# Extra context rows worked in three depths, and their queries spread over heads by VectorE in the second cross attention

## The edit

The stage of the extra context rows becomes three deep. While pair i attends, the queries of pair i + 1 and the norm of pair i + 2 are made, and pair i - 1 goes through the output projection. The first pairs' norms move into the last pair of the self attention. The four loops over pairs are written out. The spreading of the queries over heads leaves this stage: GpSimd copies the transposed queries into the last head's place of `Qall`, and in the second cross attention VectorE multiplies them into the other seven places and then masks the last in place, once per batch, one slot before the batch's first scores. The turn's maxima are transposed and reduced earlier in their slot.

```diff
+DCA_ROWS = ((2, 0), (0, D))
...
+def pair(i):
+    return range(i * G, (i + 1) * G) if i < NT // G else None
...
+                if t == 0:
+                    wait(pe, dve_q1m, b)
...
                         keys_1T(*tile_at(first, u, KEY + 2)[:2])
+                    if X == 1 and turn is not None:
+                        maxima_T(1, turn)
...
                         scores_1(*score[:2])
-                    if turn is not None:
-                        maxima_T(X, turn)
+                    if X == 0 and turn is not None:
+                        maxima_T(0, turn)
...
             def dca_queries(js):
-                norm_T(js, 4 * NT)
                 for g, j in enumerate(js):
                     wait(pe, act_xT, 4 * NT + j)
                     wait(pe, act_q1, j - G)
...
                     front_1([j + G for j in js], False)
                 else:
+                    norm_T(range(G), 4 * NT)
                     dca_queries(range(G))
                 self_probabilities_T(js, NT, lambda j: (act_e, NT + j))
                 self_weighted(js, NT)
+                if not more:
+                    norm_T(range(G, 2 * G), 4 * NT)
                 context_out(js, NT, SA, wo1, None)
                 if not more:
                     dca_queries_T(range(G))
@@ -1059,13 +1073,12 @@
                 tiles(i, True)
             tiles(NT // G - 1, False)
-            def tiles(i, more):
-                js = [i * G + g for g in range(G)]
+            def dca_scores(js):
...
-                    wait(pe, dve_x, 4 * NT + j - G)
+                    wait(pe, dve_x, 4 * NT + (j if j < G else j - 2 * G) - G)
...
-                if more:
-                    dca_queries([j + G for j in js])
+            def dca_rows(js):
+                for g, j in enumerate(js):
+                    project([DCA.cT[:, g, k] for k in range(KC)], [wo_x1[:, k, :] for k in range(KC)], 2, DCA_ROWS[g][0],
+                            ready=(act_cT, 2 * NT + j), first=DCA_ROWS[g][1])
+            def dca_probabilities_T(js):
...
-                context_out(js, 2 * NT, DCA, wo_x1, 2)
-                if more:
-                    dca_queries_T([j + G for j in js])
-            for i in range(NT // G - 1):
-                tiles(i, True)
-            tiles(NT // G - 1, False)
-            wait(pe, dve_q1m, NT - 1)
+            def dca_context_T(js):
+                for g, j in enumerate(js):
+                    wait(pe, dve_cx, 2 * NT + j)
+                    for k in range(KC):
+                        ins = pe.transpose(PS[:, S_BANKS[g][1], k * P:(k + 1) * P], DCA.cx[:, g, k * P:(k + 1) * P], ident[:, :])
+                    ins.then_inc(pe_cT.sem, 1)
+            for i in range(NT // G):
+                js, after = pair(i), pair(i + 1)
+                if after:
+                    dca_queries(after)
+                dca_scores(js)
+                if i > 0:
+                    dca_rows(pair(i - 1))
+                dca_probabilities_T(js)
+                if pair(i + 2):
+                    if i > 0:
+                        wait(pe, dve_x, 4 * NT + js[0] - 1)
+                    norm_T(pair(i + 2), 4 * NT)
+                dca_weighted(js)
+                dca_context_T(js)
+                if after:
+                    dca_queries_T(after)
+            dca_rows(js)
...
-                    wait(act, dve_q1m, j - G)
+                    wait(act, pool_q1m, j - G)
...
+            for i in range(NT // G):
+                js, after = pair(i), pair(i + 1)
+                if after:
+                    dca_query_squares(after)
...
-                if more:
-                    dca_query_squares(after)
+                if pair(i + 2):
+                    norm_T(pair(i + 2), 4 * NT)
                 context_out(js, 2 * NT, DCA, bvcol)
-                if more:
+                if after:
                     dca_queries_T(after)
-            with loop(act, 0, NT // G - 1) as i:
-                tiles(i, True)
-            tiles(NT // G - 1, False)
...
+            def norm(js, L, J):
+                norm_stats(js, L, J)
+                norm_rows(js, L)
...
+            def masked_queries_1(b):
+                q = Qall[:, b].rearrange("p m (h s) -> p m h s", h=HM)
+                last = q[:, :, HM - 1, :]
+                dve.tensor_tensor(q[:, :, 0:HM - 1, :], last.unsqueeze(2).broadcast_to([P, 2, HM - 1, S]),
+                                  hmask[:, 0:HM - 1].unsqueeze(1).unsqueeze(3).broadcast_to([P, 2, HM - 1, S]), ALU.mult)\
+                   .then_inc(dve_q1m.sem, 1)
+                dve.wait_ge(dve_q1m.sem, dve_q1m.done(b) - 1)
+                dve.tensor_scalar(last, last, hmask[:, HM - 1:HM], None, ALU.mult).then_inc(dve_q1m.sem, 1)
...
+                    if X == 1 and batch_at(first, u, SCORE - 1) is not None:
+                        masked_queries_1(batch_at(first, u, SCORE - 1))
...
+                    if X == 1 and turn is not None:
+                        maxima(B + turn)
...
-                    dca_query_sums(range(G))
+                    norm_stats(range(G, 2 * G), 4 * NT, 4 * NT)
+                    dca_query_bias(range(G))
+                    for j in range(G):
+                        dca_query_sum(j, j)
+                    norm_rows(range(G, 2 * G), 4 * NT)
                 normal_context(js, NT, SA)
                 if not more:
-                    dca_normal_queries(range(G))
                     dve.wait_ge(act_kd, 4)
                     dca_masked_keys(range(G))
+                    for j in range(G):
+                        dca_normal_query(j, j)
                 add_rows(js, 3 * NT, banks=(3, 6))
...
-            def tiles(i, more):
-                js = [i * G + g for g in range(G)]
-                after = [j + G for j in js]
-                if more:
-                    norm(after, 4 * NT, 4 * NT)
-                less_largest(js, 2 * NT, DCA, lambda g: PS[:, S_BANKS[g][0], 0:H * NDCA].rearrange("p (m z) -> p m z", m=KC), DCA.mx,
-                             lambda g: DCA.Z[:, g, :].rearrange("p (m h t) -> p m h t", m=KC, h=HM))
-                if more:
-                    dca_query_sums(after)
+            def dca_less_largest(g, j):
+                s = PS[:, S_BANKS[g][0], 0:H * NDCA].rearrange("p (m h t) -> p m h t", m=KC, h=HM)
+                wait(dve, pe_s, 2 * NT + j)
+                top_of = DCA.mx[:, g, :].rearrange("p (m h) -> p m h", m=KC)
+                dve.tensor_reduce(top_of, s, AX.X, ALU.max).then_inc(dve_mx.sem, 1)
+                wait(dve, dve_mx, NT + j)
+                dve.tensor_tensor(DCA.Z[:, g, :].rearrange("p (m h t) -> p m h t", m=KC, h=HM), s,
+                                  top_of.unsqueeze(3).broadcast_to([P, KC, HM, NDCA]), ALU.subtract).then_inc(dve_z.sem, 1)
+            def dca_add_rows(js):
+                add_rows(js, 4 * NT, banks=[bank for bank, _ in DCA_ROWS], first=[first for _, first in DCA_ROWS])
+            for i in range(NT // G):
+                js, after, next_but_one = pair(i), pair(i + 1), pair(i + 2)
+                if next_but_one:
+                    norm_stats(next_but_one, 4 * NT, 4 * NT)
+                if after:
+                    dca_query_bias(after)
+                if next_but_one:
+                    norm_rows(next_but_one, 4 * NT)
+                for g, j in enumerate(js):
+                    if after:
+                        dca_query_sum(g, after[g])
+                    dca_less_largest(g, j)
+                if i > 0:
+                    dca_add_rows(pair(i - 1))
+                if after:
+                    dca_masked_keys(after)
+                    dca_normal_query(0, after[0])
                 normal_context(js, 2 * NT, DCA)
-                for g, j in enumerate(js):
-                    wait(dve, act_q1, j)
-                    for m in range(KC):
-                        dve.tensor_tensor(Qall[:, bass.ds(2 * j, 2), m].rearrange("p b (h s) -> p b h s", h=HM),
-                                          DCA.qT[:, g, m, 0:R].rearrange("p (b s) -> p b s", b=2).unsqueeze(2)
-                                          .broadcast_to([P, 2, HM, S]),
-                                          hmask[:, :].unsqueeze(1).unsqueeze(3).broadcast_to([P, 2, HM, S]), ALU.mult)\
-                           .then_inc(dve_q1m.sem, 1)
-                if more:
-                    dca_normal_queries(after)
-                    dca_masked_keys(after)
-                add_rows(js, 4 * NT, banks=(3, 6))
-            with loop(dve, 0, NT // G - 1) as i:
-                tiles(i, True)
-            tiles(NT // G - 1, False)
+                if after:
+                    dca_normal_query(1, after[1])
+            dca_add_rows(js)
             dve.wait_ge(pool_init, 14)
+            wait(dve, pool_q1m, NT - 1)
             cross_attention(1)
             dve.wait_ge(sp_xs, 32)
             with loop(dve, 0, NT // G) as i:
...
-            with loop(pool, 0, NT // G) as i:
```

(82 more changed lines are left out.)

## What the kernel has to compute

```python
b, s1, _ = x.shape
y_dca = y[:, -DCA:, :]
y_main = y[:, :-DCA, :]
kv_dca = (y_dca @ Wkv_dca + bkv_dca).reshape(b, DCA, 2, H, HD)
k_dca = _ln(kv_dca[:, :, 0], kn_dca_w, kn_dca_b)
v_dca = kv_dca[:, :, 1]
q = _ln((x @ Wq + bq).reshape(b, s1, H, HD), qn_w, qn_b)      # x is normalised by the caller
k = _ln(kv[..., :HD], kn_w, kn_b)                             # kv: y_main @ Wk, Wv, with biases
v = kv[..., HD:]
ctx = _attn(qT, k.transpose(0, 2, 1, 3), v.transpose(0, 2, 1, 3))
ctx_dca = _attn(qT, k_dca.transpose(0, 2, 1, 3), v_dca.transpose(0, 2, 1, 3))
ctx = ctx + DCA_WEIGHT * ctx_dca
return ctx @ Wo + bo
```

## Where the time went without the edit

| what | before |
|---|---|
| time, median of 3 runs | 2656.95 us (2656.66 to 2662.8) |
| profiled execution, own time | 2656.5 us |
| its span in the trace | 2654.7 us |
| busy, of the span: TensorE / VectorE / ScalarE / GpSimd | 92% / 75% / 62% / 67% |
| chain that ended last: TensorE / VectorE / issue / ScalarE / GpSimd | 71% / 13% / 7% / 6% / 2% |
| granted TensorE clock, mean | 0.971 |

### Its profile

One profiled execution on the slowest core, in us unless ns is written; L12 is line 12 of the kernel. 1 busy time (PEld: TensorE's weight loads), 2 busy tenths in 40 slices (PEclk: granted clock), 3 DMA queues, 4 the chain that ended last, 5 costly groups with the idle time before them and its releaser, 6 DMA issues.

```text
span 2654.7 us, 54321 instructions
## 1 busy us (share of the span) xinstructions
PE 2444.4 (92%) x16666; PEld 1683.1 (63%) x16666; DVE 1984.7 (75%) x2994; ACT 1655.7 (62%) x4993; POOL 1787.5 (67%) x963
## 2 busy tenths in 40 slices
PE   6898999999999999999998888699999999998798
PEld 5566767777777777777775666455555555555555
DVE  4365898888888888888887466568787787877554
ACT  3334776767666676667763223279888888888411
POOL 1044798888888888888883112398888888888200
PEclk9699999999999999999999899699999999999899
DMA  4001000000000000000001200100000000000200
GB/s 146 0 32 36 13 24 18 24 22 21 23 20 23 20 24 19 25 23 20 19 10 37 74 8 1 32 21 19 19 17 19 16 19 17 19 19 2 75 4 11
DMA packets 51919, 65.82 MB, mean 25 GB/s; under 512 B 4900, under 2 KB 48360, under 8 KB 50280
## 3 DMA queue, kind: packets, MB, share of 16 engines
q1 hardware_dynamic: 51656, 62.53, 7.9%
HBM read 58.58 MB, written 3.93 MB: 24 GB/s over the span
## 4 chain that ended last, share of the span: by engine, by line
PE 71%; DVE 13%; issue 7%; ACT 6%; POOL 2%; DMA 1%; DVEq 1%; SPq 0%; ACTq 0%; POOLq 0%
PE PS L761 10%; PE PS L798 8%; PE PS L690 8%; PE PS L692 8%; PE PS L691 8%; PE PS L574 5%; PE PS L823 3%; PE PS L1140 3%; PE PS L777 3%; PE PS L752 2%; PE PS L903 2%; DVE big L1735 2%; DVE ssr L1695 2%; PE PS L743 2%; DVE big L1707 1%
## 5 line engine op out<-in xcount | busy, mean ns | idle before, releaser
L2245 POOL TENSOR_TENSOR rkr<-ssr,nhalf 125x16 f32<-125x16 f32 x192 | 655.3, 3428 | 100.6 <-DVE ssr L1787 100.4
L2228 POOL TENSOR_TENSOR rkr<-vek,nhalf 125x16 f32<-125x16 f32 x192 | 613.3, 3194 | 17.7 <-issue 1.8
L690 PE MATMUL PS<-w_hi,c_hi 128*125 128x512 f32 x960 | 488.9, 509 | 22.2 <-ACT mdiag L1281 7.6
L1695 DVE TENSOR_REDUCE ssr<-big 125x4 f32<-125x512 f32 x448 | 295.9, 681 | 157.2 <-ACT big L1275 154.3
L692 PE MATMUL PS<-w_hi,c_lo 128*125 128x512 f32 x960 | 380.4, 396 | 0.0
L691 PE MATMUL PS<-w_lo,c_hi 128*125 128x512 f32 x960 | 380.3, 396 | 0.0
L1275 ACT ACTIVATE big<-PS 125x512 f32<-125x512 f32 x448 | 272.8, 614 | 96.0 <-DVE ssr L1695 94.7
L761 PE MATMUL PS<-big,keyT 128*125 (+3 forms) x768 | 326.5, 548 | 0.2 <-ACT big L1310 0.2
L1281 ACT ACTIVATE xT<-PS 125x128 f32<-125x128 f32 x640 | 180.8, 282 | 232.5 <-PE PS L692 231.6
L1724 DVE TENSOR_TENSOR big<-big 125x896 f32<-125x896 f32 (+1 forms) x264 | 289.5, 1096 | 15.0 <-ACT big L1310 10.2
L1338 ACT ACTIVATE big<-big 125x896 f32<-125x896 f32 (+1 forms) x288 | 275.4, 958 | 6.2 <-DVE big L1804 5.8
(11 more groups left out here) (291 smaller groups left out, 5168.1 us busy)
## 6 DMA issues: line engine op xcount, KB each, us to landing
big<-in_ctxT_dram SPq DMA_DIRECT2D x128, 187.5 KB, 2.4
big<-in_ctx_dram SPq DMA_DIRECT2D x64, 187.5 KB
big<-in_w_dram SPq DMA_DIRECT2D x1, 2560.0 KB, 9.8
big<-in_wq_x_dram SPq DMA_DIRECT2D x1, 2048.0 KB, 8.0
big<-in_wo_x_dram SPq DMA_DIRECT2D x1, 2048.0 KB, 16.9
vo_out<-vo SPq DMA_DIRECT2D x1, 2048.0 KB, 6.2
big<-in_factors_dram SPq DMA_DIRECT2D x1, 2048.0 KB, 8.8
vo<-vo_out SPq DMA_DIRECT2D x4, 448.0 KB, 3.9
```

Source lines behind the costliest of these rows:

```text
L690: pe.matmul(out, l_hi, r_hi, start=True, stop=False)
L1695: dve.tensor_reduce(ssr[0:CR, t % 2, 4 * n:4 * n + 4], sqr[0:CR, (sum(SUMS[:t]) + i) % 2, :].rearrange("p (h d) -> p h d", h=4), AX.X, ALU ...
L2228: pool.tensor_tensor(rkr[0:CR, t % 6, :], vek[0:CR, t % 2, :], nhalf[0:CR, 0:H], ALU.pow)\
L2245: pool.tensor_tensor(rkr[0:n_rows, t % 6, :], ssr[0:n_rows, t % 2, :], nhalf[0:n_rows, 0:H], ALU.pow)\
```

## Forecast, written ahead of the run

It took a serial chain per pair to bound the extra-rows stage and a nearly full TensorE the second cross attention. A gain of 16 to 17 us against a 15 us loss nets about -2 us: 2655 us, range 2643 to 2666.

## On the chip

Change in run time: -0.34%.

The changed kernel takes 2651.3 us in the median of 9 runs, where the kernel before takes 2657.01 us in 9 runs beside it. The ratio is 0.9966, with a 95% interval of 0.9953 to 0.998. That is 9 us faster by the ratio, a little more than 0.3%, inside the forecast range and on its faster side; the two medians differ by 5.7 us. The profiled execution took 2649.63 us, with a span of 2645.4 us.

A forecast was written before the change was run, and what follows sets the result against it.

The forecast's parts named there:

- within 0.3%: Whole kernel: the time stays within 0.3% of the kernel before; chance 0.60, against 0.24 for faster and 0.16 for slower.
- two large terms that nearly cancel: Stage of the extra context rows gains 16 to 17 us; second cross attention loses 15 us; net about -2 us.
- Before, a pair is one serial chain with its whole attention in it.: Extra context rows, old order: norm, queries, two GpSimd powers and attention follow one another, 20.08 us from add to add.
- A loop of queries, squares and two powers remains: Extra context rows, new order: 14 to 15 us a pair; three pairs gain some 5.5 us each, 16 to 17 us.
- the two surcharges: Extra context rows: TensorE's halved clock at times and the projection ahead of the probabilities keep a pair from 13 us.
- The projection, ahead of the probabilities, holds a pair up.: Extra context rows: the output projection's new place helps keep a pair at 14 to 15 us instead of 13.
- Taking four multiplies off VectorE in the stage: Extra context rows: four 896-wide multiplies per pair, 1.08 us each, leave VectorE.
- The last pair gains nothing.: Last pair of the extra context rows: without queries to prepare, it gains nothing.
- The masking stalls TensorE for nearly all of its 1.2 us: Second cross attention, slot before the turn: about 1.2 us of spreading per batch meets 0.05 us of slack before TensorE's transposes.
- The earlier maxima: Second cross attention: transposing and reducing the turn's maxima earlier gives back about 0.15 us.
- Fifteen batches lose.: Second cross attention: fifteen batches at about 1.0 us lose 15 us; the first batch's masking fills idle time.
- The strongest way to the other side: Extra context rows: low-clock projection delays context and second query normalisation; 18 us a pair, only 6 us gained, about 2666 us.

## Afterwards

### Why the prediction was nearly right in its time, and where its steps missed

The prediction gave 2655 us, 2643 to 2666, with "within 0.3%" likeliest. The kernel takes 2651.3 us, ratio 0.9966 (0.9953 to 0.998), which is just beyond that class, with an interval that reaches into it; "faster" had a chance of 0.24. The plan of two large terms that nearly cancel was right. The first came out at its forecast size by two errors that offset each other, the second at about half of its size, and the sum at -9 us instead of -2.

The main cause of the outcome: the stage of the extra context rows became 17.3 us shorter (93.38 to 76.11 us), and the masking moved into the second cross attention gave 8.45 us of it back (781.45 to 789.90 us). Another 2.4 us went outside the traced span (4.2 us instead of 1.8 us in every execution). That the stage's 17.3 us meet the forecast 16 to 17 us is luck: three pairs gained 22.8 us and the start of the stage lost 5.5 us.

- *Before, a pair is one serial chain with its whole attention in it.* The first half was right. The chain of the kernel before goes over the norm, the queries, the squares, GpSimd's two powers, the masked keys and the adds; the pair's attention runs beside it.
- *A loop of queries, squares and two powers remains, 14 to 15 us a pair, as the lower clock at times and the projection keep it from 13; three pairs gain 16 to 17 us.* The loop became shorter as said, and its price was the mis-sized term. Three pairs went from 60.41 to 37.59 us, 12.5 us a pair, so they gained 22.8 us. Neither of the two surcharges appeared. The first pair, with no projection in it, took 12.88 us at a granted clock of 0.73; the second, with a projection, took 11.86 us at a granted clock of 1.00, with TensorE busy 9.87 of 11.80 us. The clock had been carried over from the stage before (0.79, busy 26 of 40 us).
- *The projection, ahead of the probabilities, holds a pair up.* It stands in the chain of the second pair for 3.33 us, but the path over GpSimd's second power ends there within 0.05 us of the same time, so it can have cost little. The old place costs more: with the projection put back to the pair's own end the stage took 87.84 instead of 76.11 us, as its 6.06 us then stand between the normalised queries and their transposes.
- *Taking four multiplies off VectorE in the stage* had no price of its own in the sum. With the three depths kept and the multiplies back behind the context, the stage took 89.29 us, 13.2 us more than after the change. With the new spreading in the old order, it took 89.03 us, 4.4 us less than before. The three depths alone gave 4.1 us and the lighter VectorE alone 4.4 us; both together gave 17.3 us. In the old order the multiplies hid mostly behind GpSimd's powers and delayed the second one by 1.43 us a pair, 4.3 us in three pairs. In three depths they stand ahead of the second query normalisation, and TensorE waited 3.28, 3.71 and 3.71 us for it in the three pairs. The granted clock of the second and third pair was 1.00 and 0.97 without them and 0.81 in both with them; no run separates the clock from the wait.
- *The last pair gains nothing.* The number was right, 21.37 us before and 21.38 us after, but not for the reason alone that it has no queries to prepare. It now also carries the projection of the pair before it: with the projection at each pair's own end, the last pair took 16.19 us from its first copy of queries instead of 22.70 us.
- *The start of the stage* was left out of the sum, and it lost 5.5 us (11.60 to 17.14 us up to the first copy of queries). ScalarE's squares stand ahead of copies that TensorE waits for, before as after. After the change they begin later, since VectorE takes the added norm's statistics ahead of the bias that they need, and TensorE's idle time between the last transposes and the weighted sum rose from 0.57 to 1.06 us. The 64 small matmuls of the weighted sum then took 5.51 us instead of 3.27, and the eight of the projection 3.21 us instead of 1.89; the added norm's transposes put 1.56 us between them. The granted clock is 0.69 from 1623.80 to 1640.50 us, where the trace before shows 1.00 from 1625.90 to 1638.00 us. That the longer gap brought the clock down is only the order of events in the trace; no run took the gap away.
- *The masking stalls TensorE for nearly all of its 1.2 us, about 1.0 us a batch net, 15 us in all.* The mechanism was right: TensorE's transposes wait 1.18 us behind 0.99 + 0.28 us of masking. Without masking a batch between ordinary turns takes 46.53 us, with it 47.57 us. The earlier maxima give back 0.25 to 0.40 us a batch, not 0.15, for which the prediction had no row. Over the eleven distances between turns that have no long stall in either trace, the net is 0.83 us on average (0.41 to 1.10 us).
- *Fifteen batches lose.* Fifteen times 0.83 us would be 12.5 us, but the cross attention lost only 8.45 us. The other four distances between turns, which hold stalls at the edges of the loops, changed by +2.52, -0.74, +1.90 and -3.90 us. The last is the largest: the last turn came 46.17 us after its forerunner, and 50.07 us before the change. No batch follows there, so no masking stands in it. In the trace before, VectorE stands still there for 2.29 us with no releaser in the profile (issue); after the change this stall is not in that place. What causes such stalls is not shown; the gain is luck and not the change's idea.
- *The strongest way to the other side* was a pair of 18 us, because the projection at the low clock delays the context. It did not come; with the projection at the pair's own end, pairs of 19 and 20.5 us did.

A rival reading is that moving the spreading made the kernel faster. It falls. With the spreading kept in the stage behind the context, and all else as changed, the kernel has a ratio of 0.9947 (0.9928 to 0.9966). In its trace the stage takes 13.2 us more than in the changed kernel (89.29 against 76.11 us) and the cross attention 15.5 us less (774.39 against 789.90 us), and its executions take 2.4 us less outside the span. By these parts the moved spreading costs 4.7 us; the whole times alone do not separate the two kernels, as their intervals meet. And the new spreading in the old order is slower than before, 1.0031 (1.0014 to 1.0049). What makes the changed kernel faster is the order in three depths and the earlier maxima; the moved spreading is at best even.

### What to carry to other kernels

Where a stage is a serial loop, first take out of the loop what depends on older data (here the norm and the output projection), and price each remaining operation by what stands beside it in the new order, not in the old: the four multiplies were worth 4.4 us in the old order and 13.2 us in the new one. Before work is moved out of a short stage, count how often it runs in the long one and whether the engine has slack in the very slot where it lands; with 0.05 us of slack there, 1.27 us of masking became 1.18 us of stall in a batch. And TensorE's clock should not be carried over from the old order: the granted clock was 0.79 in the stage before and 1.00 in the second pair after, but 0.69 at the start of the stage, where it had been 1.00.

### What the runs showed of the hardware

- A GpSimd power of 112x16 takes 2.91 us alone. With the old spreading put beside it in the three-deep stage, a run of eight VectorE multiplies over two inputs in SBUF began 0.11 us after the power, and the power took 8.64 us, its own time and about that of the whole run (2.91 + 1.43 + 4.09 = 8.43). The four multiplies took 4.09 us there as in the kernel before, so the two did not share; the power waited. The Trainium skill, "SBUF — State Buffer", section "Who interferes with whom", says that a VectorE tensor_tensor with both inputs in SBUF contends with GpSimd's reads for a port pair that the two share, and that this pair is an exclusive lock. The trace agrees that the one waits and does not share, with 8.64 us beside 2.91; here the wait lasted over all eight multiplies, and the power waited although its record begins first. In the kernel after, the third pair's second power takes 4.40 us beside masked keys of 1.42 us, which fits as well. In the kernel before, a power that began 1.0 us ahead of the four multiplies took its 2.91 us.
- The granted clock of TensorE stood at 1.00, its upper level (2.4 GHz), in a pair of the changed kernel that kept it busy 9.87 of 11.80 us. With the projection at the pair's own end it stood at 0.58, mostly the lower level (1.2 GHz), in a pair that kept it busy 17.16 of 20.50 us; four matmuls of the projection took 2.05 us in that kernel's first pair, and take 1.12 us in the second pair of the changed one. The busy share alone does not tell the clock, since slower matmuls are themselves busy time.
- Idle time of TensorE or VectorE without a releaser (issue), 1.4 to 2.6 us long, appears at the edges of the loop over batches, in different batches of the different kernels: after the change, turns that are otherwise about 47.7 us apart are 51.27 and 51.17 us apart, four batches (one pass of the loop) from each other. Two kernels with the same work in the cross attention (no masking, early maxima) differ there by 2.9 us (777.25 and 774.39 us), while the three with masking and early maxima agree within 0.5 us (789.46 to 789.90 us).
